# Head attention of the second layer: the sums of products on TensorE through the identity, one more step of pipeline

## The diff under test

The score products are laid out as nine blocks of 256 columns, and TensorE adds the blocks up in a PSUM bank, with the identity as the stationary operand, for tiles 0 to 6. For tiles 0, 2, 4 and 6 the value products with the exponentials beside them (160 columns for each of 16 keys) are summed in the same way, which gives the denominators too. Tile 7 keeps its score sum on VectorE, and the odd tiles keep the value sum there. The loop has ten steps in place of nine: products of tile j, maximum of tile j - 1, values of tile j - 2. The exponential's steps are spread 4, 3, 4, 3, 4, 3, 2 from j = 3, and one runs in the middle of a tile's score sums. ScalarE turns k, and turns v only for odd tiles.

```diff
-PER_TILE = 4
+EXPM_SLOTS = [0, 0, 0, 4, 3, 4, 3, 4, 3, 2]
...
+SCORES_ON_PE = T - 1
+
+
+def values_on_pe(j):
+
+    return j % 2 == 0
...
-        prod = [ws[:, k * H * H * D:(k + 1) * H * H * D] for k in range(3)]
+        prod = [ws[:, 0:H * H * D], Gf[:, T * C:T * C + H * H * D]]
+        pv_sums = ws[:, H * H * D:H * H * D + H * H * (D + 1)].rearrange("p (k h d) -> p k h d", k=H, h=H)
+        pv_rows = ws[:, 7168 - H * H * D:7168].rearrange("p (h d k) -> p h d k", h=H, d=D)
...
-                    k = 6 - (4, 4, 2)[n] * b
+                    k = 6 + (-4, -4, 1)[n] * b
...
+
+            def head_scores(j, between):
+
+                pe.wait_ge(hprod_done, j + 1)
+                o = claim(("hs", j), 4)
+                for d in range(D):
+                    last = pe.matmul(o[:, 0:H * H], ident[:], prod[j % 2][:, d * H * H:(d + 1) * H * H], start=(d == 0), stop=(d == D - 1))
+                    if d == D - 1:
+                        last.then_inc(filled[4], 1)
+                    if d == D // 2:
+                        for k in between:
+                            exponential(k)
+
+            def head_outputs(j):
+
+                evacuated(pe, ("hqkv", j))
+                o = claim(("ho", j), 6)
+                for k in range(H):
+                    last = pe.matmul(o[:, 0:H * (D + 1)], ident[:], pv_sums[:, k].rearrange("p h d -> p (h d)"),
+                                     start=(k == 0), stop=(k == H - 1))
+                last.then_inc(filled[6], 1)
 
...
-                    norm_bound(0)
-                    for half in range(2):
-                        ada_vectors(2, half)
-                    gate_vectors(2)
-                    norm_bound(1)
-                    for j in range(T + 1):
-                        for k in expm_steps(j):
+                    for j in range(T + 2):
+                        steps = expm_steps(j)
+                        for k in steps[0:2]:
                             exponential(k)
-                        if 1 <= j < T - 3:
-                            head_values(j + 3)
+                        if j < SCORES_ON_PE:
+                            head_scores(j, steps[2:3])
+                        else:
+                            for k in steps[2:3]:
+                                exponential(k)
+                        if j == 0:
+                            for half in range(2):
+                                ada_vectors(2, half)
+                            gate_vectors(2)
+                        if j == 1:
+                            norm_bound(0)
+                            norm_bound(1)
+                        for k in steps[3:]:
+                            exponential(k)
+                        if j >= 2 and values_on_pe(j - 2):
+                            head_outputs(j - 2)
+                        if 2 <= j < T - 2:
+                            head_values(j + 2)
...
+                    if values_on_pe(j):
+                        dve.wait_ge(head_keys, j + 1)
+                    else:
+                        dve.wait_ge(head_turned, j // 2 + 1)
+                    q, k = psum[:, j % 4, 0:C], hk[:, j, :]
+                    if j < SCORES_ON_PE:
+                        dve.tensor_tensor(prod[j % 2].rearrange("p (d h k) -> p d h k", d=D, h=H),
+                                          q.rearrange("p (h d) -> p d h", h=H).unsqueeze(3).broadcast_to([128, D, H, H]),
+                                          k.rearrange("p (d k) -> p d k", d=D).unsqueeze(2).broadcast_to([128, D, H, H]),
+                                          ALU.mult).then_inc(hprod_done, 1)
...
+                def less_maximum(j):
+
+                    S = hS[:, j % 4]
+                    if j < SCORES_ON_PE:
+                        o = full(dve, ("hs", j))[:, 0:H * H].rearrange("p (h k) -> p h k", h=H)
+                    else:
+                        o = S
+                        then(dve.tensor_reduce(S, prod[j % 2].rearrange("p (h k d) -> p h k d", h=H, k=H), AX.X, ALU.add))
+                    then(dve.tensor_reduce(hmax[:, j % 2], o, AX.X, ALU.max))
+                    dve.tensor_tensor(S, o, hmax[:, j % 2].unsqueeze(2).broadcast_to([128, H, H]),
+                                      ALU.subtract).then_inc(empty(("hs", j)) if j < SCORES_ON_PE else hsum_done, 1)
+
+                def weighted(j):
+
+                    dve.wait_ge(hp_done, j + 1)
+                    S, v = hS[:, j % 4], psum[:, j % 4, :]
+                    if values_on_pe(j):
+                        p, v = pv_sums[:, :, :, D], v[:, 2 * C:3 * C].rearrange("p (k d) -> p k d", k=H)
+                        dve.tensor_tensor(pv_sums[:, :, :, 0:D], p.unsqueeze(3).broadcast_to([128, H, H, D]),
+                                          v.unsqueeze(2).broadcast_to([128, H, H, D]), ALU.mult).then_inc(empty(("hqkv", j)), 1)
+                    else:
+                        v = v[:, C:2 * C].rearrange("p (d k) -> p d k", d=D)
+                        dve.tensor_tensor(pv_rows, S.unsqueeze(2).broadcast_to([128, H, D, H]),
+                                          v.unsqueeze(1).broadcast_to([128, H, D, H]), ALU.mult).then_inc(empty(("hqkv", j)), 1)
+
+                def output_rows(j):
+
+                    o = hO[:, j, :].rearrange("p (h d) -> p h d", h=H)
+                    if values_on_pe(j):
+                        sums = full(dve, ("ho", j))[:, 0:H * (D + 1)].rearrange("p (h d) -> p h d", h=H)
+                        then(dve.reciprocal(hden[:, j], sums[:, :, D]))
+                        dve.tensor_tensor(o, sums[:, :, 0:D], hden[:, j].unsqueeze(2).broadcast_to([128, H, D]),
+                                          ALU.mult).then_inc(empty(("ho", j)), 1)
+                    else:
+                        evacuated(dve, ("hqkv", j))
+                        then(dve.tensor_reduce(hden[:, j], hS[:, j % 4], AX.X, ALU.add))
+                        dve.reciprocal(hden[:, j], hden[:, j])
+                        then(dve.tensor_reduce(o, pv_rows, AX.X, ALU.add))
+                        dve.tensor_tensor(o, o, hden[:, j].unsqueeze(2).broadcast_to([128, H, D]), ALU.mult).then_inc(head_norm, 1)
+
+                for j in range(T + 2):
                     if j == 3:
                         exponential_start()
                     if j < T:
-                        S = hS[:, j % 4]
                         products(j)
+                    if j == 1:
+                        ada_vectors(2)
+                        generators()
                     if j == 2:
                         norm_bound()
-                        ada_vectors(2)
                     exponentials(j, 0)
-                    if j < T:
-                        if j >= 4:
-                            dve.wait_ge(ho_done, j - 3)
-                        dve.tensor_reduce(S, prod[j % 2].rearrange("p (h k d) -> p h k d", h=H, k=H), AX.X, ALU.add).then_inc(hsum_done, 1)
-                    if j == 1:
-                        generators()
+                    if 1 <= j < T + 1:
+                        less_maximum(j - 1)
                     exponentials(j, 1)
-                    if j < T:
-                        dve.wait_ge(hsum_done, j + 1)
-                        then(dve.tensor_reduce(hmax[:, j % 2], S, AX.X, ALU.max))
-                        dve.tensor_tensor(S, S, hmax[:, j % 2].unsqueeze(2).broadcast_to([128, H, H]), ALU.subtract).then_inc(hs_done, 1)
-                    t1 = j - 1
-                    S1 = hS[:, t1 % 4]
-                    if j >= 1:
-                        dve.wait_ge(hp_done, t1 + 1)
-                        dve.tensor_reduce(hden[:, t1], S1, AX.X, ALU.add)
-                    if j >= 1:
-                        pv = prod[2].rearrange("p (h d k) -> p h d k", h=H, d=D)
-                        vv = psum[:, t1 % 4, C:2 * C].rearrange("p (d k) -> p d k", d=D)
-                        if t1:
-                            dve.wait_ge(ho_done, t1)
-
-                        dve.tensor_tensor(pv, S1.unsqueeze(2).broadcast_to([128, H, D, H]),
-                                          vv.unsqueeze(1).broadcast_to([128, H, D, H]), ALU.mult).then_inc(empty(("hqkv", t1)), 1)
-                    exponentials(j, 2)
-                    if j >= 1:
-                        evacuated(dve, ("hqkv", t1))
-                        dve.reciprocal(hden[:, t1], hden[:, t1])
-                        dve.tensor_reduce(hO[:, t1, :].rearrange("p (h d) -> p h d", h=H), pv, AX.X, ALU.add).then_inc(ho_done, 1)
-                    exponentials(j, 3)
-                    if j >= 1:
-                        dve.wait_ge(ho_done, t1 + 1)
-                        o = hO[:, t1, :].rearrange("p (h d) -> p h d", h=H)
-                        dve.tensor_tensor(o, o, hden[:, t1].unsqueeze(2).broadcast_to([128, H, D]), ALU.mult).then_inc(head_norm, 1)
-                dve.wait_ge(head_norm, T)
+                    if 3 <= j < T + 1 and values_on_pe(j - 3):
+                        output_rows(j - 3)
```

(118 more changed lines are left out.)

## The program it belongs to

```python
qkv = (x @ qkv_w + qkv_b).reshape(n, t, 3, H, DH)      # H = 16, DH = 9
q, k, v = qkv[:, :, 0], qkv[:, :, 1], qkv[:, :, 2]
attn = jax.nn.softmax(jnp.einsum('nthd,ntkd->nthk', q * DH ** -0.5, k), axis=-1)
out = jnp.einsum('nthk,ntkd->nthd', attn, v)
out = out.transpose(0, 2, 1, 3).reshape(n, t, d)
```

## Where the time went without the edit

| what | value |
|---|---|
| time, median of 3 runs | 710.53 us (708.22 to 710.72) |
| time of the profiled execution | 708.32 us |
| its span | 706.5 us |
| busy: TensorE / VectorE / ScalarE / GpSimd | 77% / 64% / 43% / 40% |
| mean granted TensorE clock | 0.868 |
| products of q and k (L1091), first and last start | 248.1 and 329.3 us |
| products of q and k, two tiles in a row | start at 304.70 and 316.90 us |
| last division (L1138), start | 349.8 us |
| granted clock, 285 to 345 us | 0.50 |

### Its profile

One profiled execution on the slowest core, in us unless ns is written; L12 is line 12 of the kernel. 1 busy time (PEld: TensorE's weight loads), 2 busy tenths in 40 slices (PEclk: granted clock), 3 DMA queues, 4 the chain that ended last, 5 costly groups with the idle time before them and its releaser, 6 DMA issues.

```text
span 706.5 us, 8326 instructions
## 1 busy us (share of the span) xinstructions
PE 542.6 (77%) x2697; PEld 331.8 (47%) x2697; DVE 452.8 (64%) x979; ACT 307.0 (43%) x438; POOL 284.8 (40%) x654
## 2 busy tenths in 40 slices
PE   4689899999778846332258864789999974999997
PEld 3456355454245534221143753445555433675576
DVE  6374788888071799999883555798888816310013
ACT  2433577776646421012435222356777662423321
POOL 4787768778868687878002001211122000000000
PEclk9978999999999965555579956799999997599999
DMA  8100030000040100000160000000000000000001
GB/s 231 25 7 23 6 122 6 5 6 4 5 151 4 47 3 2 1 2 0 35 235 1 1 0 0 1 0 1 1 0 1 1 0 1 1 1 0 1 0 34
DMA packets 16858, 17.07 MB, mean 24 GB/s; under 512 B 12000, under 2 KB 14800, under 8 KB 16336
## 3 DMA queue, kind: packets, MB, share of 16 engines
q10 hardware_dynamic: 3552, 9.76, 4.5%
q1 hardware_dynamic: 13264, 6.78, 3.6%
HBM read 14.84 MB, written 0.59 MB: 22 GB/s over the span
## 4 chain that ended last, share of the span: by engine, by line
PE 59%; DVE 24%; ACT 8%; issue 5%; DMA 2%; ACTq 1%; DVEq 0%
PE psum L540 9%; PE psum L530 9%; PE psum L582 8%; PE psum L564 8%; PE psum L514 7%; PE psum L355 5%; PE psum L595 4%; DVE nmx L1054 4%; DVE ws L1091 3%; ACT ws L1357 3%; DVE ws L1127 2%; DVE oT L1108 2%; DVE tmp L1133 2%; PE psum L476 1%; DMA ws<-in_skew_tail 1%
## 5 line engine op out<-in xcount | busy, mean ns | idle before, releaser
L1054 DVE TENSOR_REDUCE nmx<-psum 128x1 f32<-128x512 f32 x256 | 173.6, 689 | 48.1 <-PE psum L540 46.1
L1357 ACT ACTIVATE ws<-psum 128x1024 f32<-128x1024 f32 x128 | 130.3, 1023 | 60.2 <-PE psum L514 58.9
L540 PE MATMUL psum<-km,q 128*128 128x512 f32 x256 | 115.5, 461 | 16.0 <-DVE nmx L1054 9.6
L540 PEld LDWEIGHTS psum<-km,q 128*128 128x128 f32 x256 | 50.0, 198 | 87.5 <-DVE nmx L1054 55.6
L514 PE MATMUL psum<-q,km 128*128 128x512 f32 x256 | 82.1, 406 | 6.1 <-DVE xe L1018 4.3
L1497 POOL TENSOR_SCALAR km<-k_tmp,neg_lo 128x512 fp32r<-128x512 f32 x16 | 25.0, 1565 | 137.1 <-DVE k_tmp L1034 136.4
L530 PE MATMUL psum<-ws 128*32 128x512 f32 x512 | 68.4, 605 | 8.9 <-ACT ws L1357 6.3
L355 PE MATMUL psum<-tB,WB 96*128 96x512 f32 (+1 forms) x92 | 73.3, 797 | 0.0
L564 PE MATMUL psum<-tA,WA 128*128 128x512 f32 (+1 forms) x120 | 66.0, 632 | 7.3 <-ACT G L1468 4.6
L1468 ACT ACTIVATE G<-psum 128x512 f32<-128x512 f32 (+1 forms) x60 | 35.6, 596 | 69.7 <-PE psum L355 69.5
L582 PE MATMUL psum<-W,G 128*128 128x144 f32 (+1 forms) x480 | 61.9, 288 | 0.5 <-DVE XX L881 0.5
(11 more groups left out here) (230 smaller groups left out, 892.8 us busy)
## 6 DMA issues: line engine op xcount, KB each, us to landing
ws<-in_skew_w ACTq DMA_DIRECT2D x1, 2048.0 KB, 7.8
WA<-in_wa SPq DMA_DIRECT2D x1, 1818.0 KB, 12.7
G<-in_ada ACTq DMA_DIRECT2D x3, 592.0 KB, 5.7
W<-in_w SPq DMA_DIRECT2D x1, 1440.0 KB, 15.6
ws<-in_wb SPq DMA_DIRECT2D x1, 1363.5 KB, 8.9
WA<-in_wa ACTq DMA_DIRECT2D x1, 952.0 KB, 7.9
W<-in_w ACTq DMA_DIRECT2D x2, 360.0 KB, 10.3
W<-in_wb ACTq DMA_DIRECT2D x1, 714.0 KB, 5.4
```

The costliest lines, as they stand in the source:

```text
L540: pe.matmul(o, q1[:, i % 2, qt * 128:(qt + 1) * 128], km[:, i % 3, c, :], start=True, stop=True).then_inc(filled[k], 1)
L1054: dve.tensor_reduce(nmx[:, g % 2, part * 4 + c:part * 4 + c + 1], o, AX.X, ALU.max, negate=True).then_inc(empty(job), 1)
L1357: act.activation(Pb[:, buf], psum[:, 2 * pr:2 * pr + 2, :], ACT.Exp, scale=float(D) ** -0.5).then_inc(empty(job), 1)
```

## Timing with the edit

Change in run time: +1.8%.

The changed kernel took 721.88 us (median of 4 runs, 720.94 to 724.07) against 709.65 us before (4 runs, 708.22 to 710.72), a ratio of 1.0178 with a 95% interval of 1.0146 to 1.0211. It is slower by 12.2 us. The profiled execution has a span of 720.5 us, the one before 706.5 us.

The account below looks back on a forecast made before the run. VectorE was taken to set the heads stage's pace. Three pairs save 1 us each, the start about 10, the end gives 5 back: about -8; transposes -2, low clock +1.5. Sum about -8.5 us: 702 us, range 688 to 717.

Parts of the forecast that it names:

- The sums' price on TensorE: Heads stage, full clock: a score tile costs about 4.3 us, a value tile about 5 us, twice that at half clock.
- The work that leaves VectorE: Heads stage: seven score sums, four value sums and four row sums leave VectorE, 29.4 us in all.
- the pace in the middle: Tile pairs beside the exponential: VectorE waits 7 us a pair, a pair takes 23.4 us, 1 us saved on each of three.
- The step that failed: the start: Three tiles before the exponential starts: no waits of the exponential's kind, about 10 us shorter.
- The other step that failed: the end: End of the heads stage: the added pipeline step takes 5 us back.
- The clock: TensorE's clock in the heads stage should hold; a part at low clock may cost 1.5 us.
- The gain of 2 us in the transposes behind the stage: Transposes after the heads stage: may gain 2 us, named along with the clock holding.
- The way to the other side: Heads stage: clock stays at half, a pair costs 35 us or more, kernel about 740 us; chance of slower 0.18.

## Afterwards

### Why the prediction was wrong

The forecast was 702 us, 8.5 us faster; the kernel took 721.9 us, 12.2 us slower.

**The main cause.** The change takes 27.6 us of work off VectorE in the heads stage (101.5 to 73.9 us busy), and gives it 38.2 us of new waits (2.9 to 41.2 us). The waits come from the order of the work: in TensorE's list sums of 4 to 7 us stand in front of small matmuls whose results VectorE wants next. 24.0 us are waits for the steps of the matrix exponential, four small matmuls each, and 15.8 us for the vectors of the third layer and the norm at the start. It is shown by moving alone: with the value sums behind the next exponential step and the third layer's vectors late in the stage, the same instructions took 702.4 us, against 721.9 us, and that is faster than before (ratio 0.9910, 0.9883 to 0.9938), with TensorE busy for 81.7 us of the stage in place of 82.7. So TensorE's amount of work is not the cause of the loss. Two things stay with this order: 11.2 us of waits in the middle of the stage, of a size that the forecast had counted in, and the end, where the deeper pipeline costs more than was forecast.

**What was right.** The sums' price on TensorE: 4.3 us forecast for a tile of score sums and 5 us for one of value sums, 4.1 and 4.35 us measured at full clock. The work that leaves VectorE: 29.4 us forecast, 27.6 us measured. And the pace in the middle: "a pair takes 24.4 - 8.0 + 7 = 23.4 us"; the products of tiles 4 and 6 start at 294.31 and 317.86 us, 23.55 us apart (the four tiles of the middle took 45.75 us, 22.9 us a pair), and VectorE stood still for 6.1 us a pair. So the mechanism, steps that wait behind sums, had been seen, and sized well, for this third of the stage.

**The step that failed: the start.** The forecast put the waits of the first three tiles at nothing. It had it that "the three tiles before the exponential starts have no such waits and come out about 10 us shorter". They came out 2.0 us shorter. VectorE does lose 17.5 us of work there (31.5 to 14.0 us busy), but it stands still for 16.1 us in place of 0.7. The change puts the third layer's vectors between the score sums of tiles 0 and 1. They take TensorE 10.7 us (257.3 to 267.9 us). VectorE waits 7.0 us for the vectors, behind the last of tile 0's sums, and 8.8 us for the transpose of the norm's bound, behind the rest of the vectors and tile 1's sums. In the kernel before, the same vectors ran while VectorE summed its own scores, and cost nothing. With the vectors moved to the end of the stage, these two waits shrank from 15.8 to 3.6 us and the stage from 115.1 to 105.3 us. The forecast looked for waits only where the exponential is, though the order of the new list could be read from the change.

**The other step that failed: the end.** "The added pipeline step at the end takes 5 us back"; from the products of tile 7 on, the stage took 39.2 us in place of 23.2, 16.0 us more. Two tiles, not one, are unfinished there. The forecast's 5 us match the work that this adds to VectorE (26.4 us busy against 21.3); the other 10.9 us are waits, which it left out. 12.2 us of the end are waits for the exponential's matmuls, against 1.6 us before, the longest of them 6.7 us behind tile 6's value sums. With those sums issued behind the last two exponential steps, each of the two waits 0.88 us, and the end takes 33.0 us. The rest isn't a matter of that order: with every exponential step left out of the stage in both kernels the end is still 11.3 us longer, 31.4 us against 20.1, of which 4.8 us are waits for the value sums themselves and 1.8 us for score sums.

**The clock.** It was forecast to hold, with 1.5 us for a part at low clock. It averaged 0.81 over the stage, 0.70 in its last part. The score sums of tile 1 took 6.96 us where those of tile 0 had taken 4.15, and the last value sums 6.50 in place of 4.35: 5 us in two places where VectorE was waiting. With the vectors moved away from the start, tile 1's sums took 4.12 us and the clock read 1.00 there. So the low clock at the start is itself an effect of the order, and a part of what the new order gained is clock. The gain of 2 us in the transposes behind the stage didn't come: TensorE sat idle for 9.2 us ahead of them, and the first group of them took 1.12 us, as before.

**The way to the other side** that was named, a clock at half through the stage and 740 us, did not happen; the kernel became slower with the clock at 0.81 in the stage (0.55 before), by waits.

What stays open: why moving the vectors alone gained 9.8 us in the profiled stage and 5.2 us in the median, and what of the waits that are left in the middle another order could take away.

### What to carry to other kernels

Before work moves to an idle engine, list what else that engine must deliver during the stage, and for whom: a sum of 4 us in front of a matmul of 0.4 us costs the waiting engine 4 us, and here such waits ate more than the whole gain. The idle share of the engine that takes the work (62% here: 39 us busy of 104) says whether it fits, not whether it comes in time. Then look at the ends of the stage with the same care as at its steady middle: the middle came out within 0.5 us a pair of its forecast, and the loss lay at the start and the end. A deeper pipeline leaves more tiles to finish when nothing is left to overlap them with: here the end grew by 16.0 us, and by 11.3 us even without the exponential. And try the order before dropping the change, since the same instructions in another order were 19.5 us faster.

### What the runs showed of the hardware

TensorE's granted clock fell while the engine was recorded as busy without a gap. The windows of the changed kernel, a microsecond each, in the run of matmuls with two columns that compute the modulation vectors:

```profile
258.00:259.00 1.00, 1.00 (x9) 0.94 (x9) 0.00 (x0) 0.00 (x0) 0.84 (x3) 1.00 0.00 0
259.00:260.00 1.00, 1.00 (x8) 0.95 (x8) 0.00 (x0) 0.00 (x0) 0.88 (x2) 1.00 0.06 11
260.00:261.00 1.00, 1.00 (x7) 0.95 (x6) 0.00 (x0) 0.00 (x0) 0.69 (x3) 0.52 0.02 2
261.00:262.00 1.00, 1.00 (x6) 0.97 (x5) 0.00 (x0) 0.00 (x0) 0.82 (x3) 0.50 0.04 4
```

From 2.4 GHz it goes to 1.2 GHz at 260 us, with TensorE busy 1.00 of 1.00 us by its records. It read 0.50 up to 273.5 us and 0.93 between 273.5 and 275 us, late in the next score sums, so the 288-column matmuls and most of the 6.96 us of sums ran at half. In the run with the vectors moved late, where TensorE's sums followed each other, it read 1.00 through the whole start (248.7 to 266.3 us). So a busy share read from a window did not promise a full clock here, and the prediction had taken a full clock from it.

These small matmuls are not cheap either: at full clock a two-column matmul (a pair of records) takes 0.26 to 0.31 us in the chain, as much as one of 144 columns (0.29 us).

The list was worked off in order here: the exponential's matmuls start at 332.12 us, when the value sums end (327.68 + 4.51 = 332.19 us, an end that is modelled), though nothing of theirs had been missing since VectorE's step had ended at 326.3 us. The Trainium skill says so in "TensorE: Matmul & The Clock Gate", section "Step-by-step: what each phase is for": matmuls stay in program order, and only weight loads are pulled ahead of running matmuls. The trace agrees.
